# More Strassen pairs, each spread over two turns, in a pairwise interaction kernel

### What is the reference?

```python
row_idx, col_idx = np.triu_indices(16, k=1)
p = emb_inputs[:, row_idx]                      # (2048, 120, 256)
q = emb_inputs[:, col_idx]
out = jnp.einsum('bpe,pef->bpf', p, weight) * q + bias
```

### What does the change do?

Of the 240 pairs of a block, 124 now go as Strassen pairs and 116 as plain pairs. A Strassen pair runs over two turns: products 1, 5, 6 and 2 in its first (where the turn calls it a) and products 7, 3 and 4 in the next (where it is b), beside the first four of the next pair. Plain pairs are cut into halves (one output chunk m, 12 matmuls), and a turn with a Strassen pair has one or two halves; 74 turns have one and 50 have two. Two of the plain pair's four PSUM banks went to the Strassen pairs, whose chain bank and C12 bank now alternate. The raw weights of both kinds come through one ring of six buffers. Second plain halves (m = 1) of turns with a Strassen pair get their bias from GpSimd, and the C21 and C22 tiles get one bias of 1024 columns and one store together. The fields have 14 places instead of 15, so some fields are loaded once more for each block (38 field loads in all, 34 before). Lines removed stand in the kernel before; of them only a few are repeated here.

```diff
 CHUNKS = EMBED // P
 BANK = 512
 TILES = COLS // BANK
-SLOTS = FIELDS - 1
+PLACES = FIELDS - 2
 STAGES = 12
+RAWS = 6
 WARMERS = 20
 HI, LO = 0, 1
 PRODUCTS = ((HI, HI), (HI, LO), (LO, HI))
...
+A12, A21, A11, A22 = 0, 1, 2, 3
 PLAIN_BLOCK = ((A11, A12), (A21, A22))
-S4, S1, S2, S3 = 3, 4, 5, 6
+W_A12, W_S3, W_S4, W_A22, W_A11, W_S1, W_S2 = range(7)
 T1, T2, T3, T4 = 0, 1, 2, 3
-R1, C11_BANK, C12_BANK = 0, 2, 3
+CHAIN, C12_BANK, C11_BANK, C22_BANK = (0, 2), (1, 3), 4, 5
+SUMS = -1
+SHARE = {15: 9, 14: 9, 13: 8, 12: 7, 11: 7, 10: 6, 9: 5, 8: 4, 7: 3, 6: 2, 5: 2}
+FIRST_FACTORS = [FIELDS - 3, FIELDS - 2] + list(range(FIELDS - 4, -1, -1))
...
+class Half:
+    def __init__(self, unit, m, banks, h):
+        self.unit, self.m, self.banks = unit, m, banks
+        self.count = CHUNKS * unit.n + m
+        self.h = h
+        self.before = None
+        self.strassens = 0
...
+def second_factors(row):
+    i = row_field(row)
+    if i == START:
+        return list(range(i + 1, FIELDS))
+    if i == 1:
+        return list(range(FIELDS - 2, 1, -1)) + [FIELDS - 1]
+    if i == 0:
+        return [13, 15, 12, 11, 10, 9, 8, 7, 1, 14, 6, 5, 4, 3, 2]
+    return list(range(FIELDS - 1, i, -1))
+def halves_by_turn(row):
     pairs = FIELDS - 1 - row_field(row)
...
+    share = SHARE.get(pairs, 0)
+    halves = CHUNKS * (pairs - share)
+    if not share:
+        return [(False, CHUNKS)] * pairs
+    trail = [(False, CHUNKS)] if row == BLOCKS * ROWS - 1 else []
+    halves -= CHUNKS * len(trail)
+    lead = []
+    while halves > 2 * share:
+        lead.append((False, CHUNKS))
+        halves -= CHUNKS
+    counts = [1] * share
+    for k in [share - 1, 0] + list(range(share - 2, 0, -1)):
+        counts[k] += sum(counts) < halves
+    return lead + [(True, c) for c in counts] + trail
 def all_turns():
...
+    turns, half = [], 0
+    pending, last_in, unit = None, {}, None
+    plains, strassens, weights = [], [], []
     for row in range(BLOCKS * ROWS):
         blk, i = row // ROWS, row_field(row)
...
+        seconds = second_factors(row)
+        plan = halves_by_turn(row)
+        first = True
+        for k, (with_a, count) in enumerate(plan):
+            turn = Turn(len(turns), row, k, len(plan))
+            turn.b = pending
+            if with_a:
+                turn.a = pending = Unit(len(strassens), blk, i, seconds.pop(0))
+                pending.turn = turn.n + 1
+                pending.plain_before = last_in.get(pending.n % 2)
+                strassens.append(pending)
+                weights.append(pending)
+                turn.opens, first = first, False
+            else:
+                pending = None
+            if turn.a or turn.b:
+                turn.h = half
+                half += 4
+            for _ in range(count):
+                m = 0 if unit is None else 1
+                if m == 0:
+                    unit = Unit(len(plains), blk, i, seconds.pop(0))
+                    plains.append(unit)
+                    weights.append(unit)
+                banks = SUMS if with_a or m == 1 else len(strassens) % 2
+                this = Half(unit, m, banks, half)
+                this.before, this.strassens = last_in.get(banks), len(strassens)
+                last_in[banks] = this
+                half += 2
+                turn.halves.append(this)
+                unit.turn = turn.n
+                if m == 1:
+                    unit = None
             if turns:
...
+                turn.prior, turns[-1].next = turns[-1], turn
             turns.append(turn)
...
+def all_biases():
+    by_act, by_pool = [], []
+    for t in TURNS:
+        for half in t.halves:
+            (by_pool if t.a and half.m == 1 else by_act).append(half.count)
+    return by_act, by_pool
+BY_ACT, BY_POOL = all_biases()
...
+        t_raw = sbuf("t_raw", [P, 4, BANK], F32)
         t_split = sbuf("t_split", [P, 2, 4, BANK], F32R)
...
+        raw = sbuf("raw", [P, RAWS, 4, P], F32)
+        s_raw = sbuf("s_raw", [P, 2, P], F32)
         w_plain = sbuf("w_plain", [P, 2, 2, 4, P], F32R)
...
         w_strassen = sbuf("w_strassen", [P, 2, 7, P], F32R)
         biases = sbuf("biases", [P, PAIRS * CHUNKS], F32)
         staged = sbuf("staged", [P, STAGES, BANK], F32)
         p5 = sbuf("p5", [P, BANK], F32)
...
+        sums = ctx.enter_context(nc.psum_tensor("sums", [P, COLS], F32))
+        parts = ctx.enter_context(nc.psum_tensor("parts", [P, 6, BANK], F32))
...
+            def load_weights(q):
+                u = WEIGHTS[q]
+                sp.dma_start(raw_of(u), wt[:, u.pair]).then_inc(raw_landed[q % RAWS], 16)
+            def load_behind_plain(u):
+                if u.raw + RAWS < len(WEIGHTS):
+                    sp.wait_ge(w_lo_ready, u.n + 1)
+                    load_weights(u.raw + RAWS)
+            def load_behind_strassen(u):
+                if u.raw + RAWS < len(WEIGHTS):
+                    sp.wait_ge(a22_lo_ready, u.n + 1)
+                    load_weights(u.raw + RAWS)
...
+            load_behind_plain(PLAIN[0])
+            load_behind_plain(PLAIN[1])
             for turn in TURNS:
...
+                a, b = turn.a, turn.b
+                if b:
+                    store_c11(b, turn.prior.h + 3)
+                for half in turn.prior.halves if turn.prior else []:
+                    store_plain(half)
+                if plain_coming(turn):
+                    load_behind_plain(plain_coming(turn))
+                if b:
+                    store_c12(b, turn.h + 2)
+                if a:
+                    load_behind_strassen(a)
+                if b:
+                    store_c2(b, turn.h)
+            for half in TURNS[-1].halves:
+                store_plain(half)
             for h in range(STAGES):
...
+                sp.wait_ge(stored[h], 16 * STORES[h])
...
+            def plain(turn, half, t):
+                u, m = half.unit, half.m
+                if t == 0:
+                    if m == 0:
+                        pe.wait_ge(w_lo_ready, u.n + 1)
+                    if half.before:
+                        pe.wait_ge(multiplied, half.before.count + 1)
+                    if half.banks != SUMS and half.strassens >= 2:
+                        pe.wait_ge(s_multiplied, 4 * (half.strassens - 1))
+                if turn.k == 0 and half is turn.halves[0]:
                     pe.wait_ge(x_lo_ready, TILES * turn.row + t + 1)
+                bank = sums[:, tile(t)] if half.banks == SUMS else parts[:, TILES * half.banks + t]
                 for c in range(CHUNKS):
                     for w, x in PRODUCTS:
...
+            def product_1(turn, a):
+                pe.wait_ge(a11_lo_ready, a.n + 1)
+                if turn.k == 0:
+                    pe.wait_ge(x_lo_ready, TILES * turn.row + 1)
+                if a.n >= 2:
+                    pe.wait_ge(s_multiplied, 4 * (a.n - 1))
+                if a.plain_before:
+                    pe.wait_ge(multiplied, a.plain_before.count + 1)
+                product(CHAIN[a.n % 2], W_A11, x_part(a, 0, 0), True, False, p1_done)
+            def product_5(a):
+                pe.wait_ge(s12_lo_ready, a.n + 1)
+                wait_t(a, T1)
+                product(C12_BANK[a.n % 2], W_S1, t_part(T1), True, False, p5_done)
+            def product_6(a):
+                wait_t(a, T2)
+                pe.wait_ge(copied, 2 * a.n + 1)
+                product(CHAIN[a.n % 2], W_S2, t_part(T2), False, False, p6_done)
+            def product_2(a):
+                pe.wait_ge(a12_lo_ready, a.n + 1)
+                product(C11_BANK, W_A12, x_part(a, 1, 0), False, True, p2_done)
+            def product_7(b):
+                pe.wait_ge(a12_lo_ready, b.n + 1)
+                wait_t(b, T3)
+                pe.wait_ge(c12_added, b.n + 1)
+                product(CHAIN[b.n % 2], W_S3, t_part(T3), False, False, p7_done)
+            def product_3(b):
+                product(C12_BANK[b.n % 2], W_S4, x_part(b, 1, 1), False, True, p3_done)
+            def product_4(b):
+                pe.wait_ge(a22_lo_ready, b.n + 1)
+                wait_t(b, T4)
+                pe.wait_ge(c22_added, b.n + 1)
+                product(CHAIN[b.n % 2], W_A22, t_part(T4), False, True, p4_done)
             pe.wait_ge(zeroed, 1)
             for _ in range(WARMERS):
                 pe.matmul(parts[:, C11_BANK], t_split[:, HI, 0, 0:P], t_split[:, HI, 0], start=True, stop=True)
             for turn in TURNS:
...
+                a, b = turn.a, turn.b
+                if b:
+                    product_7(b)
+                if a is None:
+                    plain(turn, turn.halves[0], 0)
+                    plain(turn, turn.halves[0], 1)
+                    if b:
+                        product_3(b)
+                        product_4(b)
+                    plain(turn, turn.halves[1], 0)
+                    plain(turn, turn.halves[1], 1)
                     continue
...
+                product_1(turn, a)
+                if len(turn.halves) == 2:
```

(266 more changed lines are left out.)

594 lines of the change are left out of this document (185 added, 409 removed).

### What did one profiled run look like?

One profiled execution on the slowest core, in us unless ns is written; L12 is line 12 of the kernel. 1 busy time (PEld: TensorE's weight loads), 2 busy tenths in 40 slices (PEclk: granted clock), 3 DMA queues, 4 the chain that ended last, 5 costly groups with the idle time before them and its releaser, 6 DMA issues.

```text
span 1263.3 us, 17362 instructions
## 1 busy us (share of the span) xinstructions
PE 1251.7 (99%) x5498; PEld 1032.1 (82%) x5498; DVE 935.6 (74%) x1093; ACT 956.5 (76%) x1433; POOL 631.6 (50%) x808
## 2 busy tenths in 40 slices
PE   9999999999999999999999999999999999999998
PEld 7788888888888888888887888888888888888886
DVE  5588878768776767686766988787777767676865
ACT  5687878877777877777767887778787777777776
POOL 2345545545645554565623455554555455545552
PEclk9999999999999999999999999999999999999999
DMA  8877878787787778688987887878787767787786
GB/s 316 308 256 283 306 283 281 251 292 291 254 287 259 260 259 287 242 285 296 367 301 272 294 286 270 292 283 289 257 292 258 287 254 256 266 286 251 251 286 237
DMA packets 140506, 351.51 MB, mean 278 GB/s; under 512 B 15104, under 2 KB 15232, under 8 KB 140416
## 3 DMA queue, kind: packets, MB, share of 16 engines
q1 hardware_dynamic: 132256, 318.95, 69.6%
q10 hardware_dynamic: 8160, 31.46, 8.1%
HBM read 98.69 MB, written 251.66 MB: 277 GB/s over the span
## 4 chain that ended last, share of the span: by engine, by line
PE 95%; DMA 3%; ACT 1%; DVE 0%; issue 0%; POOL 0%; SPq 0%; ACTq 0%; DVEq 0%
PE sums L360 57%; PE parts L370 35%; DMA w_raw<-wt 3%; PE parts L360 3%; ACT staged L497 1%; ACT x_split L467 0%; DVE x_split L656 0%; DVE staged L697 0%; ACT w_plain L433 0%; POOL w_plain L598 0%; SPq L300 0%; ACTq L521 0%; DVEq L693 0%; ACTq L466 0%
## 5 line engine op out<-in xcount | busy, mean ns | idle before, releaser
L360 PE MATMUL sums<-x_split,w_plain 128*128 128x512 f32 x3264 | 803.4, 389 | 2.7 <-DVE x_split L656 2.7
L360 PEld LDWEIGHTS sums<-x_split,w_plain 128*128 128x128 f32 x3264 | 612.3, 188 | 131.7 <-issue 4.3
L697 DVE TENSOR_TENSOR staged<-sums,fields 128x1024 f32<-128x1024 f32 x272 | 332.7, 1223 | 61.8 <-PE sums L360 58.8
L497 ACT ACTIVATE staged<-staged,biases 128x1024 f32<-128x1024 f32 x292 | 333.9, 1147 | 31.6 <-DVE staged L697 27.0
L703 DVE TENSOR_TENSOR staged<-parts,fields 128x512 f32<-128x512 f32 x376 | 250.3, 686 | 122.7 <-PE parts L370 114.0
L370 PE MATMUL parts<-t_split,w_strassen 128*128 128x512 f32 x1128 | 317.3, 390 | 0.0
L504 ACT ACTIVATE staged<-staged,biases 128x512 f32<-128x512 f32 x376 | 261.4, 721 | 26.9 <-DVE staged L703 26.9
L598 POOL TENSOR_TENSOR w_plain<-w_raw,w_plain 128x512 fp32r<-128x512 f32 x146 | 189.9, 1301 | 173.1 <-ACT w_plain L433 167.2
L370 PEld LDWEIGHTS parts<-t_split,w_strassen 128*128 128x128 f32 x1128 | 210.8, 188 | 45.3 <-DVE t_split L662 2.0
L370 PE MATMUL parts<-x_split,w_strassen 128*128 128x512 f32 x846 | 237.5, 389 | 0.0
L370 PEld LDWEIGHTS parts<-x_split,w_strassen 128*128 128x128 f32 x846 | 158.8, 188 | 33.0
(11 more groups left out here) (23 smaller groups left out, 615.0 us busy)
## 6 DMA issues: line engine op xcount, KB each, us to landing
out<-staged SPq DMA_DIRECT2D x292, 512.0 KB, 4.1
out<-staged SPq DMA_DIRECT2D x376, 256.0 KB, 3.5
w_raw<-wt SPq DMA_DIRECT2D x146, 256.0 KB, 4.5
fields<-xt ACTq DMA_DIRECT2D x30, 1024.0 KB, 7.6
ws_raw<-wt SPq DMA_DIRECT2D x94, 256.0 KB, 4.4
fields<-xt SPq DMA_DIRECT2D x3, 1024.0 KB, 10.4
fields<-xt SPq DMA_DIRECT2D x2, 512.0 KB, 5.6
biases<-bt SPq DMA_DIRECT2D x1, 120.0 KB, 10.1
```

The costliest lines, as they stand in the source:

```text
L360: mm = pe.matmul(sums[:, m, tile(t)] if own else parts[:, TILES * m + t], w_plain[:, u.n % 2, w, PLAIN_BLOCK[m][c]], x_split[:, turn.row % ...
L497: nc.scalar.activation(tile_of, tile_of, ACTF.Identity, bias=biases[:, column:column + 1]).then_inc(biased, 1)
L697: nc.vector.tensor_tensor(plain_stage(turn, m), done, fields[:, slot_of(u.j), m], ALU.mult).then_inc(multiplied, 1)
```

### How fast was the old version?

| What | Value |
|---|---|
| Time, median of 3 runs | 1265.82 us (1265.78 to 1268.4) |
| The profiled execution's own time | 1265.1 us |
| Its span in the profile | 1263.3 us |
| TensorE busy | 1251.7 us (99%) |
| VectorE busy | 935.6 us (74%) |
| ScalarE busy | 956.5 us (76%) |
| GpSimd busy | 631.6 us (50%) |
| Mean granted TensorE clock | 1.000 |
| HBM traffic over the span | 351.51 MB, 277 GB/s |

### What was predicted before the run?

TensorE was taken to bound the kernel everywhere: 1265.8 us less 20.4 us for 90 matmuls gave a floor of 1245.4 us. With 1 to 5 us of waits and under 1 us for field loads, it predicted 1248 us, range 1244.5 to 1260.

### What happened to the run time?

The kernel needs nearly the same time, 0.38% more.

The changed kernel takes 1271.74 us (median of 6 runs, 1270.47 to 1274.42), the kernel before 1266.83 us beside it. The ratio is 1.0038 with a 95% interval of 1.0023 to 1.0052: slower by 0.4%, little but clear of the noise, where 1248 us and at most 1260 us were forecast.

What follows compares the result with a forecast made beforehand.

Steps and rivals of the forecast that it cites:

- The saving: On TensorE, 90 of 5498 matmuls go at 0.2267 us each: 20.4 us, all on the path.
- the term for new waits: At hand-overs in the 74 one-half turns and at starts of rows: 1 to 5 us, plus under 1 us for field loads.
- four more field loads: Four field loads added to the kernel's loads: under 1 us of waits.
- nearly every hand-over has 1 to 2 us to spare: Between engines: the order spreads a pair over two turns, leaving nearly every hand-over 1 to 2 us.
- its bunched work at the starts of rows: On VectorE at row starts, three lowerings of T bunch up; counted within the 1 to 5 us of waits.
- The danger: In 74 turns with one plain half, 7.5 us each: GpSimd has up to 6.9 us of work, ScalarE some 6.1.
- The route by which it said the time could come out slower: Late GpSimd or ScalarE link holds TensorE 0.5 us in each of 74 short turns: 37 us, 1282 us; slower 0.05.
- The loads of the engines: Busy times: VectorE some 987 us, ScalarE some 900, GpSimd 960 at most; all below 80% on the mean.
- The prediction's bound for it: On GpSimd, a bias of 1024 elements costs at most twice the 1.3 us of its 512-element subtraction.

### Why was the prediction wrong?

- **The saving was right.** 30 more Strassen pairs take 90 matmuls off TensorE, 90 x 0.2267 = 20.4 us, and the page counts 5408 for 5498. With all the later field loads cut from 1 MB to 64 KB (the kernel then leaves out most of the fields' data) the same instruction stream on TensorE took 1249.26 us, against 1266.15 us for the kernel before beside it.

- **The step that failed is the term for new waits**, "1 to 5 us" with under 1 us for four more field loads, and within it the claim that nearly every hand-over has 1 to 2 us to spare. In the medians that were measured side by side the term came to 1271.74 - (1266.83 - 20.4) = 25.3 us. The prediction followed the engines' queues, but not the staging ring. VectorE writes every result into a ring of 12 staging tiles, where it gets its bias and from which it is stored; a turn with a Strassen pair runs one or two halves of a plain pair, 12 matmuls each, beside it. The tiles of C21 and C22, two of the four parts of a Strassen pair's result, are taken at the start of a turn and given back last: both are biased and stored together once C21 is multiplied. Where a turn with two plain halves is followed by another, the first half of the second one takes just these tiles in a ring of 12. At 131 us it was computed 3.7 us after their store was issued, and the median store takes 4.4 us. In the kernel before, VectorE never waited for a store.

- **The main cause of the slower time is that these stores land late behind a 1 MB field load, while the ring has no room for it.** The place at 131 us shows it: field load issued at 127.84 us, store issued at 131.20 us, landed after 7.01 us; VectorE idle for 5.82 us, TensorE for 3.22 us. Of the 32 turns whose first half takes the tiles like this, five have a field load issued in the turn before; their stores took 6.56 to 10.79 us and TensorE waited in each of the five, 13.9 us in all. In the other 27 the stores took 2.6 to 4.7 us and TensorE waited in none. With the field loads of the second block alone cut to 64 KB the kernel took 1255.25 us, and with all the later ones cut 1249.26 us, 22.5 us below the changed kernel's 1271.74 us; the five stores then took 3.0 to 4.3 us. Two more staging tiles, at four weight buffers in both runs, took TensorE's waits for the halves' multiplications from 17.8 to 5.8 us and the time from 1317.21 to 1301.69 us. Either remedy takes away all of TensorE's waits behind the stores of C21 and C22, so both conditions are needed. The Trainium skill's page "DMA: Bandwidth & Descriptors", section "Queues, rings and completion order", says that the queues of SyncE and ScalarE are rings on the same 16 DMA engines, which take turns between them packet by packet. By that rule a load issued by ScalarE shares the engines with a store issued by SyncE, and the trace agrees: the store took 7.01 us with the load in flight.

- **The rest of the new waits, 5.4 us, comes from the one pair of banks for plain halves.** In short rows the first turn with a Strassen pair has only three matmuls (0.68 us) between two halves that use the same pair, while the multiplication that empties it takes 1.23 us. That is six waits of 0.83 to 1.24 us. They stay with small loads (5.4 us) and with the longer ring (5.8 us). In five of the six VectorE was idle just before the multiplication, so its bunched work at the starts of rows, for which the prediction had allowed, is not their cause.

- **The waits cost more than their length.** In the profiles TensorE was idle for 29.3 us, against 11.6 us before, and its busy time fell by 11.1 us instead of 20.4 us: 17.7 us more idle time and 9.3 us of slower matmuls against the 20.4 us saved. Behind the three longest waits (3.22, 4.85 and 3.23 us) 12 matmuls took 4.53, 4.61 and 4.48 us, where 12 behind a short wait took 3.0 us, and the mean granted clock was 0.72 from 140 to 145 us. With all the later field loads small the same matmuls were busy for 1233.0 us, 7.6 us less, at a mean granted clock of 1.000.

- **The danger was put in the wrong turns.** The prediction named the 74 short turns of 7.5 us with one plain half as the hard ones. The stretches that hold nearly all of them lost 0.3 us in 750. The loss was in the turns of 10.2 us with two halves, where eight tiles of the ring are used in a turn instead of six: in the rows of 5 to 8 pairs, and once, with the longest wait, where the last row of block one ends on two such turns and two field loads are issued. With the new order and only 94 Strassen pairs, so that every Strassen turn had two halves, the kernel took 1341.07 us with TensorE waiting 53.1 us for the same multiplication, 34.5 us of it behind field loads. The route by which it said the time could come out slower, a late link in ScalarE's or GpSimd's queue in each short turn, did not occur: TensorE waited 1.2 us for ScalarE and never for GpSimd. ScalarE had a small part in two of the five places, at 175 and 807 us: it rounded operands of the next row before it added the bias to C21, so that the store was issued about 1.2 us later than it could have been.

- **The loads of the engines were right** (VectorE 979 us for 987, ScalarE 903 for 900, GpSimd 845 for at most 960), and they had no part in the answer. The four added field loads were put at under 1 us by their bytes; what matters is where a load stands ahead of a store. Whether the four added ones are worse than the 30 old ones was not tried.

- **What stays open.** The ring of 14 with six weight buffers was not tried, nor a kernel that stores C22 by itself as soon as it is biased, nor one with separate banks for the two halves. Why the matmuls are slow behind some long waits and not behind others is open too: with the small loads in the second block alone a wait of 3.30 us stood at the same place of block one, and the 12 matmuls behind it took 3.02 us.

### What carries over to other kernels?

When the order of work changes, work out for each buffer of a ring when it is taken, when its store is issued and who takes it next; mean busy shares say nothing about that. Give a store the latency that it has behind the largest load in flight (here 6.6 to 8.1 us behind one of 1 MB and 10.8 us behind two), not the median of 4.4 us. A tile that is taken first and given back last should not be the one that the very next step needs.

### What was not expected of the hardware?

- GpSimd added the bias to 1024 elements with one tensor input in 1127 ns, no slower than ScalarE with its 1150 ns, while its subtraction of 512 elements with two tensor inputs took 1374 ns. The prediction's bound for it was 2.6 us. The Trainium skill's page "GPSIMD Engine Reference", section "Engine selection", calls operations with one input roughly line-rate and those with two about twice as slow as VectorE's; these two rows go the same way, with 684 ns for VectorE's multiplication of 512 elements.

```profile
L765 POOL TENSOR_TENSOR w_plain<-raw,w_plain 128x512 fp32r<-128x512 f32 x116 | 159.4, 1374 | 97.8 <-ACT w_plain L618 95.1
...
L811 POOL TENSOR_SCALAR staged<-staged,biases 128x1024 f32<-128x1024 f32 x87 | 98.0, 1127 | 73.8 <-DVE staged L891 73.6
```

- A wait of TensorE of just over 3 us brought matmuls at the lower clock in one run and not in another. Behind the wait of 3.22 us that ended at 139.5 us the mean granted clock was 0.86 in the 10 us from 140 us on, and 1.00 from 150 us on. In the run with small field loads in the second block alone, the wait at the same place was 3.30 us, and the granted clock stayed at 1.00.
